# Axial attention on one core: a new order of the steady loop on all engines, other PSUM banks for the turned maxima and the output projection, and row statistics by bn_aggr

**Profile.** One profiled execution on the slowest core, in us unless ns is written; L12 is line 12 of the kernel. 1 busy time (PEld: TensorE's weight loads), 2 busy tenths in 40 slices (PEclk: granted clock), 3 DMA queues, 4 the chain that ended last, 5 costly groups with the idle time before them and its releaser, 6 DMA issues.

```text
span 335.2 us, 9852 instructions
## 1 busy us (share of the span) xinstructions
PE 300.2 (90%) x3754; PEld 215.8 (64%) x3754; DVE 247.9 (74%) x490; ACT 201.5 (60%) x324; POOL 200.5 (60%) x191
## 2 busy tenths in 40 slices
PE   2777888999999999999999999999999999999775
PEld 1555665676767676766666676767676767666544
DVE  1497977777787786868686877777878867656864
ACT  0102567776767676767776867767676767675430
POOL 7004589956849493949495867768494829266000
PEclk9997999999999999999999999999999999999998
DMA  6940093847382839384755647392929293757411
GB/s 175 299 113 0 3 231 75 198 100 170 72 186 67 185 79 202 79 174 108 152 130 125 157 104 178 77 205 51 200 54 204 57 203 81 170 116 192 94 33 31
DMA packets 36422, 42.99 MB, mean 128 GB/s; under 512 B 5392, under 2 KB 22416, under 8 KB 36400
## 3 DMA queue, kind: packets, MB, share of 16 engines
q1 hardware_dynamic: 34272, 40.00, 52.8%
q0 software_dynamic: 720, 1.97, 2.4%
q10 hardware_dynamic: 1408, 0.72, 0.8%
HBM read 4.92 MB, written 4.19 MB: 27 GB/s over the span
## 4 chain that ended last, share of the span: by engine, by line
PE 64%; ACT 16%; issue 7%; DVE 6%; DMA 3%; POOL 1%; SPq 1%; ACTq 1%; DVEq 0%
PE work_b L848 11%; PE work_b L958 10%; PE sum_ps L933 9%; PE attn_ps L948 9%; PE work_a L848 8%; ACT probs L491 7%; PE score_ps L921 6%; ACT gate_t L473 4%; DMA x_sb<-in_x 3%; PE score_ps L913 3%; ACT qk L460 3%; PE score_ps L896 2%; PE work_a L835 2%; DVE ch_stats L623 2%; PE work_a L903 1%
## 5 line engine op out<-in xcount | busy, mean ns | idle before, releaser
L678 DVE TENSOR_REDUCE row_max<-score_ps 128x8 bf16<-128x1024 f32 x64 | 76.5, 1218 | 52.1 <-PE score_ps L896 52.1
L491 ACT ACTIVATE probs<-score_ps,exp_scale 128x1024 f32<-128x1024 f32 x64 | 70.0, 1122 | 9.3 <-PE score_ps L921 9.3
L384 POOL TENSOR_TENSOR qk_part<-qk,qk_part 128x512 f16<-128x512 f32 x60 | 69.0, 1181 | 4.1 <-ACT qk_part L466 4.1
L375 POOL TENSOR_TENSOR xt_lo<-xt,xt_cut 128x512 fp32r<-128x512 f32 x14 | 18.0, 1285 | 62.5 <-DVE xt_cut L565 62.5
L958 PE MATMUL work_b<-wo_sb,og 128*128 128x128 f32 x248 | 35.3, 285 | 4.8 <-ACT gate_t L473 3.8
L933 PE MATMUL sum_ps<-probs,twos 128*32 128x512 f32 x256 | 34.9, 618 | 1.8 <-ACT probs L491 1.8
L948 PEld LDWEIGHTS attn_ps<-probs,v_sb 128*32 128x32 f32 x1024 | 28.6, 112 | 11.9 <-issue 10.8
L958 PEld LDWEIGHTS work_b<-wo_sb,og 128*128 128x128 f32 x248 | 30.0, 191 | 9.6 <-issue 7.1
L948 PE MATMUL attn_ps<-probs,v_sb 128*32 128x128 f32 x1024 | 35.1, 279 | 0.0
L466 ACT CAST qk_part<-qk 128x512 f16<-128x512 f32 x60 | 35.0, 646 | 0.0
L921 PE MATMUL score_ps<-stack 128*128 128x128 f16 x512 | 34.1, 220 | 0.0
(11 more groups left out here) (146 smaller groups left out, 628.8 us busy)
## 6 DMA issues: line engine op xcount, KB each, us to landing
stack<-qk_part SPq DMA_DIRECT2D x241, 128.0 KB, 2.4
out<-y_sb SPq DMA_DIRECT2D x32, 128.0 KB, 1.9
x_sb<-in_x SPq DMA_DIRECT2D x7, 512.0 KB, 9.2
stack<-qk_part POOLq DMA_DIRECT2D x15, 128.0 KB, 4.1
x_sb<-in_x SPq DMA_DIRECT2D x2, 256.0 KB, 5.8
w_sb<-in_L_conv_Wkv ACTq DMA_DIRECT2D x1, 256.0 KB, 7.8
w_sb<-in_L_conv_Wq ACTq DMA_DIRECT2D x1, 128.0 KB, 6.7
w_sb<-in_L_conv_Wg ACTq DMA_DIRECT2D x1, 128.0 KB, 7.5
```

The lines of the kernel that those rows point to most:

```text
L384: nc.gpsimd.tensor_tensor(qk_part[:, b, 2 * j + 1, g], qk[:, g, j], qk_part[:, b, 2 * j, g], ALU.subtract).then_inc(qk_lo, 1)
L491: nc.scalar.activation(probs[:, pb, HALVES[half]], score_ps[:, HALVES[half]], ACT.Exp, scale=exp_scale[:, 1:2]).then_inc(probs_sb, 1)
L678: nc.vector.reduce_max(row_max[:, quads, 0:PAIR * HG], score_ps[:, quads], AX.X).then_inc(max_sb, 1)
```

**Timings so far.**

- time, median of 3 runs: 336.08 us (335.51 to 336.81)
- the profiled execution's own time: 336.91 us
- its span in the trace: 335.2 us
- TensorE matmuls busy: 300.2 us, 90%
- VectorE busy: 247.9 us, 74%
- ScalarE busy: 201.5 us, 60%
- GpSimd busy: 200.5 us, 60%
- mean granted clock of TensorE: 0.99
- shares of the chain that ended last: TensorE 64%, ScalarE 16%, issue 7%, VectorE 6%, DMA 3%

**Task.**

```python
def reference(x, ln_g, ln_b, Wq, Wkv, Wg, bg, Wo, bo):     # x: (1, 64, 128, 128) float32
    # h = 64 rows of w = 128 tokens with d = 128 channels; HEADS = 8, DIM_HEAD = 32
    v = group_norm(x, G=32)                  # statistics over all tokens and the 4 channels of a group
    mu = mean(v, -1); var = mean((v - mu) ** 2, -1)
    xf = (v - mu) * rsqrt(var + 1e-5) * ln_g + ln_b
    q, k, vv = xf @ Wq, *split(xf @ Wkv)     # (64 * 128, 256) each
    dots = einsum('bhid,bhjd->bhij', q * 32 ** -0.5, k)    # attention inside each row of 128 tokens
    out = einsum('bhij,bhjd->bhid', softmax(dots), vv)
    out = out * sigmoid(xf @ Wg + bg) @ Wo + bo
    return x + out
```

**Change tried.** The work of a step is put in another order on TensorE, VectorE, ScalarE, GpSimd and the DMA queue of SyncE. The casts of three of the four parts of q and k (upper parts on ScalarE, lower parts on GpSimd) and the 16 stack copies of step it + 1 are now made in step it, where before those of step it + 2 were; the products of q and k are still made two steps ahead. The stack copies that need no lower part may start before the lower parts are there. The turned maxima go to `score_ps[:, 0, 0]` in place of `work_a`, and the output projection to `attn_ps[:, 0]` in place of `work_b`, so that `attend` now waits for `add_residual` of the pair before. The transpose of x of step it + 2 moves to the first half of step it, and the first products of q and k are issued one by one. Six VectorE operations that combine a row's statistics become four bn_aggr and one addition; the mean is subtracted instead of its negative added. `gate` is split into four functions, between which the other VectorE work of the first half step is put. The last step has no order of its own any more, and GpSimd makes no stack copies for it.

```diff
+        out_bank = attn_ps[:, 0]
+        turned_max = score_ps[:, 0, 0]
...
             def copy_stacks(it, b):
                 sp.wait_ge(qk_hi, 4 * it + 4)
-                sp.wait_ge(qk_lo, 4 * it)
                 if not is_int(it) or it >= 2:
                     sp.wait_ge(score_done[1], 2 * it - 2)
                 for slot, r in SP_SLOTS if is_shared(it) else ALL_SLOTS:
+                    if (slot, r) == (1, 0):
+                        sp.wait_ge(qk_lo, 4 * it)
                     copy_stack(sp, b, slot, r, stacked[b])
...
             def step(it, b):
                 if has_prev(it):
                     store(2 * it - 2, 0)
+                    if has_next(it):
+                        copy_stacks(it + 1, 1 - b)
                     store(2 * it - 1, 1)
-                if has_second(it):
-                    copy_stacks(it + 2, b)
 
             steps_of(sp, step)
...
             def step(it, b):
-                if not has_prev(it):
-                    residual(it)
-                elif has_fourth(it):
+                late = has_prev(it) and has_next(it)
+                if late:
+                    lower_part(it + 1, 1 - b, 0, 1)
+                residual(it)
+                if late:
+                    lower_part(it + 1, 1 - b, 1, 0)
+                if has_second(it):
+                    xt_lower(it + 2, b)
+                if late:
+                    lower_part(it + 1, 1 - b, 1, 1)
+                if has_third(it):
+                    layer_norm(it + 3, 1 - b)
+                if has_prev(it) and has_fourth(it):
                     group_norm(it + 4, b)
                 if has_second(it):
-                    xt_lower(it + 2, b)
-                if has_third(it):
-                    layer_norm(it + 3, 1 - b)
-                if has_prev(it):
-                    residual(it)
-                if has_second(it):
-                    for g in range(HG):
-                        lower_parts(it + 2, b, g)
-                if is_int(it) and it == STEPS - 3:
-                    pool.wait_ge(qk_lo, 4 * (STEPS - 1))
-                    pool.wait_ge(score_done[1], 2 * it + 2)
-                    pool_stacks(b, 2)
+                    lower_part(it + 2, b, 0, 0)
...
+                nxt, second = has_next(it), has_second(it)
+                late = has_prev(it) and nxt
+
+                if late:
+                    upper_part(it + 1, 1 - b, 0, 1)
+                if second:
+                    take_xt(it + 2)
                 take_max(2 * it)
+                if nxt:
+                    take_v(it + 1, 1 - b, 0)
+                if late:
+                    upper_part(it + 1, 1 - b, 1, 0)
+                if nxt:
+                    take_v(it + 1, 1 - b, 1)
+                if late:
+                    upper_part(it + 1, 1 - b, 1, 1)
                 for half in range(2):
                     softmax_exp(2 * it, 0, half)
+                if nxt:
+                    take_gates(it + 1, 1 - b, 0)
+                if second:
+                    xt_upper(it + 2, b)
+                if nxt:
+                    take_gates(it + 1, 1 - b, 1)
+
+                if second:
+                    take_qk(it + 2, 0, 0)
                 take_max(2 * it + 1)
+                if second:
+                    upper_part(it + 2, b, 0, 0)
                     take_qk(it + 2, 0, 1)
+                for half in range(2):
+                    softmax_exp(2 * it + 1, 1, half)
+                if second:
+                    for j in range(2):
+                        take_qk(it + 2, 1, j)
 
...
             def ln_combine(it, b):
-
-                mean_e, sq_e, mean_o, sq_o = (ln_stats[:, b, :, i] for i in (1, 2, 4, 5))
-                dve.wait_ge(ln_bn, 3 * it + 1)
-                nc.vector.tensor_tensor(ln_tmp[:, 0], mean_e, mean_o, ALU.add)
-                nc.vector.tensor_tensor(ln_tmp[:, 1], mean_e, mean_o, ALU.subtract)
-                nc.vector.scalar_tensor_tensor(ln_tmp[:, 2], sq_e, C * EPS, sq_o, ALU.add, ALU.add).then_inc(ln_bn, 1)
-                dve.wait_ge(ln_bn, 3 * it + 2)
-                nc.vector.scalar_tensor_tensor(ln_tmp[:, 3], ln_tmp[:, 1], 0.25, ln_tmp[:, 1], ALU.mult, ALU.mult)
-                nc.vector.tensor_scalar(ln_mv[:, b, 0], ln_tmp[:, 0], -0.5, None, ALU.mult).then_inc(ln_bn, 1)
-                dve.wait_ge(ln_bn, 3 * it + 3)
-                nc.vector.scalar_tensor_tensor(ln_mv[:, b, 1], ln_tmp[:, 2], 1.0 / C, ln_tmp[:, 3], ALU.mult,
-                                               ALU.add).then_inc(ln_mv_ready, 1)
+                for s in range(ROWS):
+                    done = nc.vector.bn_aggr(ln_mv[:, b, s], ln_stats[:, b, s])
+                done.then_inc(ln_bn, 1)
+
+            def ln_variance(it, b):
+                dve.wait_ge(ln_bn, 2 * it + 2)
+                nc.vector.tensor_scalar(ln_mv[:, b, :, 1], ln_mv[:, b, :, 1], EPS, None, ALU.add).then_inc(
+                    ln_mv_ready, 1)
 
...
+                prev = has_prev(it)
+
                 find_max(2 * it, 0)
+                if prev:
+                    add_residual(it - 1, 0, 0)
                 find_max(2 * it, 1)
+                if prev:
+                    invert(2 * it - 1)
                 if has_second(it):
                     cut_xt(it + 2)
+                if has_third(it):
+                    ln_stats_of(it + 3, 1 - b)
+                    dve.wait_ge(ln_bn, 2 * it + 7)
+                if prev:
+                    gate_attention(it - 1, 1 - b, 1)
                 if has_third(it):
                     ln_combine(it + 3, 1 - b)
+                if prev:
+                    inverses_to_psum(2 * it - 1)
+                if has_third(it):
+                    ln_variance(it + 3, 1 - b)
+                if prev:
+                    divide_by_sums(2 * it - 1, 1)
+                if not prev:
+                    first_group_norm(it + 4)
+
+                find_max(2 * it + 1, 0)
+                if prev:
+                    add_residual(it - 1, 1, 1)
+                find_max(2 * it + 1, 1)
+                invert(2 * it)
                 gate(it, b, 0, 0)
 
             steps_of(dve, step)
+            add_residual(STEPS - 1, 0, 0, work_b)
+            invert(2 * STEPS - 1)
+            gate(STEPS - 1, (STEPS - 1) % 2, 1, 1)
+            add_residual(STEPS - 1, 1, 1, work_a)
...
-            def transpose_max(pair, free_sem, free_at):
+            def transpose_max(pair):
                 pe.wait_ge(max_sb, 2 * pair + 2)
-                pe.wait_ge(free_sem, free_at)
-                nc.tensor.matmul(work_a[:, 0:P], row_max[:].rearrange("p r k -> p (r k)"), minus_ident[:],
+                nc.tensor.matmul(turned_max[:], row_max[:].rearrange("p r k -> p (r k)"), minus_ident[:],
                                  start=True, stop=True).then_inc(max_ps, 1)
...
+                if not last and (not is_int(pair) or pair >= 1):
+                    pe.wait_ge(y_rdy, pair)
...
-            def project_out(pair, pb, free_sem, free_at, bank=work_b):
+            def project_out(pair, pb, bank=out_bank):
                 pe.wait_ge(og_sb, pair + 1)
-                pe.wait_ge(free_sem, free_at)
                 for s in range(PAIR):
                     for g in range(HG):
                         done = nc.tensor.matmul(bank[:, s * C:(s + 1) * C], og[:, pb, g, s * P:(s + 1) * P],
                                                 wo_sb[:, g], start=(g == 0), stop=(g == HG - 1))
                 done.then_inc(y_ps, 1)
+
+            def project_qk_part(it, b, g, j):
+                pe.wait_ge(xt_hi_rdy, it + 1)
+                upper_heads(j, g, b, first_qk_banks[j])
+                pe.wait_ge(xt_lo_rdy, it - 1)
+                lower_heads(j, g, b, first_qk_banks[j]).then_inc(qk_ps, 1)
 
...
                 nxt, prev, second = has_next(it), has_prev(it), has_second(it)
 
                 scores_by_query(it, b, 0, 0)
-                if not nxt:
-                    return last_step(it, b)
                 if prev:
-                    project_out(2 * it - 2, 0, qk_sb, 4 * it + 3)
+                    project_out(2 * it - 2, 0)
                 scores_by_query(it, b, 0, 1)
-                if not prev:
-                    project_qk(1, 1, 1)
                 if prev:
                     sum_probs(it - 1, 1, 1)
+                else:
+                    project_qk(1, 1, 1)
+                if second:
+                    pe.wait_ge(qk_sb, 4 * it + 4)
+                    transpose_x(it + 2, b)
+                if nxt:
+                    pe.wait_ge(qk_sb, 4 * it + 3)
+                    project_v(1 - b, 0)
+                transpose_max(2 * it)
+                if prev:
                     attend(it - 1, 1 - b, 1, 1)
+                if second:
+                    pe.wait_ge(xt_sb, it + 3)
+                elif nxt:
+                    pe.wait_ge(qk_sb, 4 * it + 4)
+                if nxt:
+                    project_v(1 - b, 1)
+                scores(it, b, 0)
+                if nxt:
```

(187 more changed lines are left out.)

12 lines of the change are left out of this document (1 added, 11 removed).

**Outcome.** Change in run time: -2.5%.

The changed kernel takes 327.30 us (median of 4 runs, 326.83 to 328.20) against 335.79 us before (335.36 to 336.81): ratio 0.9746, 95% interval 0.9713 to 0.9779. The profiled execution took 326.83 us with a span of 325.1 us.

The account below looks back on a forecast made before the run. The prediction took TensorE to bound the steady loop, so that only its gaps could be won. From 336.1 us it took 5.6 us for 14 steps and added 0.5 us for the last step: 331.0 us, range 326.0 to 338.0.

Parts of the forecast that it names:

- the gate (0.5 us in two steps): On TensorE, the output projection waits 0.5 us for a gate to leave work_b; another bank removes this wait.
- TensorE is the bound and only its gaps can be won: Steady loop: matmuls fill 17.22 and 17.20 us of 17.84 and 17.75 us steps; gaps are 0.55 to 0.62 us.
- 0.4 us a step: Gain expected from TensorE's gaps in each steady step, 5.6 us over 14 steps.
- The wait of the turned maxima for the copy of x: On TensorE, maxima wait for ScalarE to copy x out of work_a, 1.7 us in two steps; another bank removes it.
- The rough scores' wait for the exponent: On TensorE, rough scores wait 1.6 us for the exponent; the change puts other products ahead of them.
- VectorE's statistics count zero: On VectorE, the shorter row statistics are off the path and gain 0 us.
- The later casts and stack copies fit: Copies take 12.0 us, starting 7 to 9 us into the step before their reader's, leaving 2 to 4 us of slack.
- The last step costs 0.5 us: The last step loses its own order and its shared copies, 0.5 us slower.
- The slower side: A loop through ScalarE or the copies exceeds TensorE's work by 0.5 us a step: 343 us; chance of slower 0.17.

**Why the prediction was right, and which of its terms missed.**

The forecast was 331.0 us, faster, within 326.0 to 338.0; measured are 327.30 us against 335.79, a gain of 8.5 us where 5.1 were forecast. The range and the mechanism (TensorE's gaps, from its waits for a shared bank and for the exponent) hold; the gain of a step was put too low, and some of the waits were weighed wrongly.

**The main cause.** The output projection left a PSUM bank that q, k, v and the gates share. In that bank TensorE waited at three places of each step: for ScalarE's copy of q and k, for a gate, and, at the products of v, for the residual to be added. The prediction counted only the gate (0.5 us in two steps). With the projection moved to the attention bank alone, in the old order (VectorE's two additions put earlier), the kernel took 328.19 against 335.88 us, 7.7 us less; with the projection put back into the old bank, and all the rest of the change kept, it took 345.82 us, 18.5 us more than the changed kernel. The second cause is the exponent, which stood behind casts on ScalarE: moved ahead of them in the old kernel, it gave 3.9 us (331.93). Both together in the old order gave 9.2 us (326.69), with no other part of the change. What is left of the first cause open is the share of the two earlier additions in it: at most the third place, 0.18 us of a step.

**TensorE is the bound and only its gaps can be won: right.** Steps went from 17.8 to 17.20 us, and the matmuls, by their modelled ends, fill the 17.20 us.

**0.4 us a step: this term was too small.** It was read from length less busy time, 0.55 to 0.62 us. With both causes removed in the old order ten of 13 steps took 16.85 to 16.96 us, so 0.84 to 0.95 us of a step before (17.80 in the mean) were lost, and the busy time of 17.2 us had hidden about 0.35 us of it. (Three steps of that run took 18.05 to 18.36 us, as the residual's addition came to wait for a store behind the stack copies; so its mean, 17.19 us, is that of the changed kernel.) The new order spends about 0.35 us again, which leaves 0.60 us a step, 7.8 us over 13 steps. Another 1.4 us lie ahead of step 1, for which the prediction had no term; no run takes them apart, and the spread between executions is in them. Piece by piece along TensorE's chain, the changed kernel against the old order with both causes removed, the four transposes of x take 0.59 us against 0.44, the second half of v 0.90 against 0.70, the first parts of q and k 1.79 against 1.62, the attention 2.02 against 1.88; the turned maxima (0.14 against 0.32) and smaller pieces take some 0.3 us off. The cost shows in the changed kernel's chain, where groups of three equal products differ by what stands ahead of them:

```profile
175.46 0.70 PE work_a L876 x3
...
177.91 0.99 PE sum_ps L960 x8
178.90 0.89 PE work_b L876 x3
179.79 0.07 PE score_ps L930
179.87 1.01 PE attn_ps L977 x32
180.88 0.90 PE work_a L876 x3
```

Behind products of the same shape three take 0.70 us; behind the sums or the attention, which are products onto 32 columns, 0.89 and 0.90 us. The new order starts more of its large products right behind those. The Trainium skill, "TensorEngine Tiling (Array Packing)", section "Key Properties", says that changing the tiling mode drains TensorE. The 0.2 us agree with that, but no run here takes that cause apart from others.

**The wait of the turned maxima for the copy of x, counted among the gaps: wrong in the old order.** It stood on the weight-load queue (0.84 us a step) while the products of the sums ran. With this wait still there, and only the projection moved, nearly all of the gain came. In the new order the maxima's bank does matter: put back, it made 333.07 us, 5.8 us more, as x is now copied out of that bank just when the maxima are due.

**The rough scores' wait for the exponent: right,** and 0.28 us of a step (3.9 us over 14).

**VectorE's statistics count zero: right for the old order, wrong for the new.** The old kernel with the projection's bank and the exponent's place changed, which took 326.69 us, has the six old operations. The changed kernel with them in place of bn_aggr took 349.31 us, 22.0 us more. In the new order they stand between the gating and the division that the output projection waits for, and GpSimd is busy there. In that run two operations on 4 elements took 1.25 and 1.07 us and ended with GpSimd's, where the same two took 0.15 and 0.16 in the kernel before, with GpSimd idle. Its steps took 18.67 us against 17.20, but 17.22 in the one late step that makes no row statistics. bn_aggr does not wait so. In the changed kernel VectorE and GpSimd do at the same time:

```profile
173.39 0.37 DVE L673 BATCH_NORM_AGGREGATE ln_mv<-ln_stats 128x2 f32<-128x6 f32 x4
173.68 0.70 DVE L705 STREAM_TRANSPOSE sum_ps<-inv_t 128x512 f32<-128x512 f32 x1
174.28 1.00 DVE L678 TENSOR_SCALAR ln_mv<-ln_mv 128x4 f32<-128x4 f32 x1
175.19 0.67 DVE L712 TENSOR_TENSOR og<-gated,sum_ps 128x512 f32<-128x512 f32 x1
```

```profile
172.85 1.16 POOL L385 TENSOR_TENSOR qk_part<-qk,qk_part 128x512 f16<-128x512 f32 x1 [1.27 <-ACT qk_part L465]
173.97 1.29 POOL L377 TENSOR_TENSOR xt_lo<-xt,xt_cut 128x512 fp32r<-128x512 f32 x1
```

Four bn_aggr take 0.37 us beside a GpSimd operation. One addition on 4 elements is held for 1.00 us, and ends with GpSimd's; the division behind it still ends at 175.86 us, 0.56 us before the projection at 176.42. The Trainium skill, "SBUF — State Buffer", section "Who interferes with whom", says that a VectorE instruction with two SBUF inputs contends with a GpSimd instruction that reads SBUF, and calls the port pair that they share an exclusive lock. The traces agree: the same operation with two SBUF inputs took 1.25 us beside GpSimd's and 0.15 us alone.

**The later casts and stack copies fit: right.** A start 7 to 9 us into the step, a reader 5.5 us into the next and 2 to 4 us of slack were estimated; measured are 7.3, 6.4 and 3.6 us. **The last step costs 0.5 us: wrong in sign;** from the start of the last step to the end 22.4 us pass against 23.6, though step 14 takes 0.3 us more, which leaves 0.9 us gained from step 14 on. **The slower side,** a loop through ScalarE or the copies, did not come: matmuls fill the whole step.

What stays open: what the late casts and copies are worth by themselves was not run, nor whether it is their place that spares the changed kernel the long steps; the exponent's 3.9 us were measured with another way of moving casts behind it.

**What to carry to other kernels.**

Where one engine is the bound, look at who shares its PSUM banks, and move the tile whose reader is late; try it alone first, since that one edit gave 7.7 us here, where the whole change gave 8.5. Length less busy time understates the gaps when ends are modelled: compare equal groups of products (0.94 against 0.76 us for six) along the chain instead. A new order removes one wait by leaning on others: each of three parts of this change, undone alone, cost 5.8 to 22.0 us, so "off the path" has to be judged anew in the new order.

**What the runs showed of the hardware.**

VectorE operations on 4 elements with two inputs in SBUF took 0.15 us by themselves and up to 1.25 us beside a GpSimd operation, with which they ended; an addition with one such input took 1.00 us in the same way. Four bn_aggr took 0.37 us while a GpSimd operation ran and were not held. Three equal products took 0.70 us behind their like and 0.89 to 0.90 us behind products onto 32 columns.
